# Two-layer graph kernel: ScalarE's share of the mask moved to another tile and place, strip ends spread, opening loads on another queue

### Which function is being tuned?

```python
# x: 8192 x 64, adj: 8192 x 8192 (f32, about 0.2% non-zero, diagonal set)
h = relu(layernorm(x))
x = x + concat([h, adj @ h / (adj.sum(1, keepdims=True) + 1)]) @ W.T      # layer 0
h = relu(layernorm(x))
support = h @ weight
mask = (adj != 0)
rank = cumsum(mask, axis=1); deg = rank[:, -1:]                           # layer 1
k = minimum(deg, 100)
pos = rank - (deg - k)
w = mask * where(pos > 0, 0.5 ** (k - pos), 0)
x = x + w @ support + bias
```

### What was edited?

OWN_TILE goes from 3 to 0, so that ScalarE makes the first tile's mask. Its place in ScalarE's program moves: find_zeros(n + 2) stood between the two ranks of group n's first tile; now find_zeros(n + 3) stands after the third tile's codes and the counts (fetch_before). It waits for only the first tile of the ring slot's old group. The strip end's steps are put at later groups, with x1_mix cut in two; strip 5 has 8 direct groups in place of 10; at the last group of a strip the direct products come before the next layer-0 product; and the nine opening loads are issued by ScalarE's queue, not by SyncE's.

```diff
-OWN_TILE = GROUP - 1
+OWN_TILE = 0
-DIRECT_GROUPS = (0, 2, 4, 6, 8, 10, 10, 12)
+DIRECT_GROUPS = (0, 2, 4, 6, 8, 8, 10, 12)
 # sync
-            load_x(0) ... load(0) ... load(3)
 # tensor
-            end_at = {(0, 0): [end_agg], (4, 0): [end_h1t], (4, 2): [end_support], (4, 3): [end_own]}
+            end_at = {(0, 0): [end_agg], (5, 2): [end_h1t], (6, 0): [end_support], (6, 2): [end_own]}
                     if opens:
                         rank(n, k, 1)
+                        for t in waiting:
+                            direct(t)
                     if n + 1 < total:
                         l0(n + 1, k)
...
-                    for t in waiting:
-                        direct(t)
+                    if not opens:
+                        for t in waiting:
+                            direct(t)
 # scalar
-                    act.wait_ge(rank_done, 2 * GROUP * (n - RING + 1))
-                nc.scalar.activation(mask[:, n % RING, OWN_TILE, :], adj[:, n % SLOTS, OWN_TILE * STRIP:],
+                    act.wait_ge(rank_done, 2 * (GROUP * (n - RING) + OWN_TILE + 1))
+                nc.scalar.activation(mask[:, n % RING, OWN_TILE, :], adj[:, n % SLOTS, OWN_TILE * STRIP:(OWN_TILE + 1) * STRIP],
-            end_at = {(0, 1): [partial_copy], (0, 2): [rank_v_copy], (3, 0): [x1_std], (4, 1): [h1t_copy],
-                      (4, 3): [support_hi], (5, 1): [support_lo, own_copy]}
+            end_at = {(0, 1): [partial_copy], (0, 2): [rank_v_copy], (4, 0): [x1_std], (5, 2): [h1t_copy],
+                      (6, 1): [support_hi], (7, 1): [support_lo, own_copy]}
+            load_x(0) ... open_load(0) ... open_load(3)
             find_zeros(1)
             piece_std(2)
+            find_zeros(2)
...
                     relu(n, k, 0)
-                    if k == 0 and n + 2 < total:
-                        find_zeros(n + 2)
                     relu(n, k, 1)
...
                     if (k, 1) == fetch_at and n + 2 < total:
                         fetch_before(n + 2)
+                    if k == 2 and 3 <= n + 3 < total:
+                        find_zeros(n + 3)
 # vector
-                nc.vector.tensor_scalar(mask[:, n % RING, 0:OWN_TILE, :].rearrange("p k i -> p (k i)"),
-                                        adj[:, n % SLOTS, 0:OWN_TILE * STRIP], 0.0, None, ALU.not_equal
+                nc.vector.tensor_scalar(mask[:, n % RING, OWN_TILE + 1:, :].rearrange("p k i -> p (k i)"),
+                                        adj[:, n % SLOTS, (OWN_TILE + 1) * STRIP:], 0.0, None, ALU.not_equal
+            end_at = {0: [x1_scale], 1: [x1_mix], 2: [x1_centre], 3: [x1_var], 4: [h1_part], 6: [residue]}
-                if s and g == 0:
-                    x1_mix(s - 1)
... (groups 0 to 4: x1_mix, x1_centre, x1_var, h1_part, residue)
+                for part in end_at.get(g, []) if s else []:
+                    part(s - 1)
```

More of the change, by code:

```diff
@@ L293, in _ @@
         def _(sp):
[L294 to L309, removed]
             def put_before(n):
@@ L398, in _ @@
             pool.wait_ge(fills, 2)
-            for half, value, base in ((0, 0.0, -GROUP), (1, 1.0, -OWN_TILE)):
+            for half, value, base in ((0, 0.0, -OWN_TILE - 1), (1, 1.0, -OWN_TILE)):
                 rows = steps_z[:, half, :].rearrange("p (c q) -> p c q", c=2)
@@ L686, in _, with open_load, load_x @@
         def _(act):
+            def open_load(n):
+                act.dma_start(adj[:, n % SLOTS, :], adj_groups[n]).then_inc(adj_in[n % SLOTS], 16)
+            def load_x(q):
+                t0, t1 = pieces[q]
+                act.dma_start(x_all[:, t0:t1, :], x_t[:, t0:t1, :]).then_inc(x_in[q], 16)
             def fetch_before(n):
@@ L795, in _ @@
             x_std_at = {(1, 2): 3, (2, 2): 4}
+            load_x(0)
+            load_x(1)
+            load_x(2)
+            open_load(0)
+            load_x(3)
+            open_load(1)
+            load_x(4)
+            open_load(2)
+            open_load(3)
             piece_squares(0)
@@ L1016, in degree, with x1_scale @@
                 nc.vector.reciprocal(st[:, 10, 0:TILES], st[:, 9, 0:TILES]).then_inc(r_ready, 1)
-            def x1_mix(e):
+            def x1_scale(e):
                 dve.wait_ge(lin_done, e + 1)
@@ L1025, in x1_mix @@
                 step(nc.vector.tensor_tensor(t_a[:], e1_ps[:].rearrange("p (t f) -> p t f", f=F), per_tile(10), ALU.mult))
+            def x1_mix(e):
                 settled()
@@ L1133, in _ @@
             e_last = strips - 1
-            end_late = {1: [x1_mix, x1_centre, x1_var], 5: [h1_part], 9: [residue]}
+            end_late = {1: [x1_scale, x1_mix, x1_centre, x1_var], 5: [h1_part], 9: [residue]}
             def sums_out(s):
```

### What did one profiled run look like?

One profiled execution on the slowest core, in us unless ns is written; L12 is line 12 of the kernel. 1 busy time (PEld: TensorE's weight loads), 2 busy tenths in 40 slices (PEclk: granted clock), 3 DMA queues, 4 the chain that ended last, 5 costly groups with the idle time before them and its releaser, 6 DMA issues.

```text
span 1188.6 us, 18132 instructions
## 1 busy us (share of the span) xinstructions
PE 1120.2 (94%) x7135; PEld 479.7 (40%) x7149; DVE 980.6 (83%) x570; ACT 904.2 (76%) x1172; POOL 50.5 (4%) x76
## 2 busy tenths in 40 slices
PE   3899999999999999999999999999999999999998
PEld 1433343334334433443344344444444444444443
DVE  7399889998987899789977987798778887877876
ACT  2678768887787778777887888778877788787863
POOL 2000000000000000000000000000000000010000
PEclk9999989999999999999999999999999999999999
DMA  8599979997998699769976987779767874587772
GB/s 353 195 369 387 381 279 362 391 380 286 347 383 331 252 346 395 282 239 349 378 262 254 341 309 275 273 285 336 281 253 253 336 266 183 216 284 271 282 275 89
DMA packets 46179, 356.77 MB, mean 300 GB/s; under 512 B 7504, under 2 KB 8528, under 8 KB 29712
## 3 DMA queue, kind: packets, MB, share of 16 engines
q10 hardware_dynamic: 28800, 299.91, 67.1%
q1 hardware_dynamic: 15072, 51.75, 12.0%
q0 software_dynamic: 2224, 3.97, 1.1%
HBM read 312.57 MB, written 41.94 MB: 298 GB/s over the span
## 4 chain that ended last, share of the span: by engine, by line
PE 66%; DVE 19%; ACT 6%; issue 5%; ACTq 2%; DMA 1%; POOL 0%; DVEq 0%; SPq 0%; POOLq 0%
PE l L483 22%; PE rank L461 10%; DVE deg_acc L990 10%; PE part L499 7%; PE tot L446 7%; PE rank L660 5%; PE part L660 5%; DVE mask L976 4%; ACT code L729 3%; PE part L461 2%; PE e L520 1%; PE e L545 1%; ACTq L736 1%; ACT mask L702 1%; ACT w_direct L724 1%
## 5 line engine op out<-in xcount | busy, mean ns | idle before, releaser
L483 PE MATMUL l<-adj,h_all 128*64 128x512 f32 x2048 | 529.7, 596 | 2.4 <-ACT neigh_t L748 2.4
L990 DVE TENSOR_TENSOR deg_acc<-deg_acc,adj 128x4096 f32<-128x4096 f32 x117 | 516.9, 4418 | 0.0
L976 DVE TENSOR_SCALAR mask<-adj 128x3072 bf16<-128x3072 f32 x128 | 225.3, 1760 | 99.6 <-PE rank L461 78.3
L461 PE MATMUL rank<-mask,here 128*64 128x512 bf16 x1264 | 245.2, 385 | 28.9 <-ACT code L729 20.8
L724 ACT ACTIVATE w_direct<-rank 128x512 int16<-128x512 f32 x312 | 181.0, 598 | 51.3 <-PE rank L461 45.4
L729 ACT ACTIVATE code<-rank 128x1024 uint8<-128x1024 f32 (+1 forms) x184 | 166.6, 911 | 55.4 <-PE rank L461 54.3
L483 PEld LDWEIGHTS l<-adj,h_all 128*64 128x64 f32 x2048 | 146.7, 137 | 79.3 <-issue 11.9
L461 PEld LDWEIGHTS rank<-mask,here 128*64 128x64 bf16 x1264 | 73.1, 109 | 225.7 <-issue 78.3
L702 ACT ACTIVATE mask<-adj 128x1024 bf16<-128x1024 f32 x128 | 135.1, 1056 | 2.3 <-DMA adj<-adj_t 2.3
L499 PE MATMUL part<-w_direct,support 128*64 128x512 bf16 x832 | 125.0, 379 | 0.0
L729 ACT ACTIVATE code<-part,rank_bias 128x1024 uint8<-128x1024 f32 x68 | 75.9, 1116 | 46.7 <-PE part L461 46.7
(11 more groups left out here) (158 smaller groups left out, 846.5 us busy)
## 6 DMA issues: line engine op xcount, KB each, us to landing
adj<-adj_t ACTq DMA_DIRECT2D x124, 2048.0 KB, 9.0
codes<-code ACTq DMA_DIRECT2D x76, 512.0 KB, 11.0
adj<-codes SPq DMA_DIRECT2D x42, 512.0 KB, 4.9
adj<-adj_t SPq DMA_DIRECT2D x4, 2048.0 KB, 17.2
mask<-codes SPq DMA_DIRECT2D x16, 512.0 KB, 5.1
code<-codes SPq DMA_DIRECT2D x9, 512.0 KB, 4.7
deg_acc<-codes SPq DMA_DIRECT2D x9, 512.0 KB, 4.4
mask<-before SPq DMA_DIRECT2D x256, 4.0 KB
```

The source lines that it names most:

```text
L461: ins = nc.tensor.matmul(bank[rows, chunks[c]], matrix[:, rows], mask[:, n % RING, k, chunks[c]], start=True, stop=True, skip_group_check= ...
L483: ins = nc.tensor.matmul(l0_ps[halves[c], :], h_all[:, place(tau), :], adj[:, n % SLOTS, cols], start=tau == 0, stop=True, skip_group_chec ...
L976: nc.vector.tensor_scalar(mask[:, n % RING, 0:OWN_TILE, :].rearrange("p k i -> p (k i)"), adj[:, n % SLOTS, 0:OWN_TILE * STRIP], 0.0, None ...
L990: nc.vector.tensor_tensor(deg_acc[:], deg_acc[:], adj[:, n % SLOTS, :], ALU.add).then_inc(deg_added, 1)
```

### How fast was the old version?

| quantity | value |
|---|---|
| time, median of 3 runs (lowest to highest) | 1190.34 us (1189.45 to 1192.12) |
| profiled execution: its time, its span | 1190.37 us, 1188.6 us |
| busy: TensorE, VectorE, ScalarE | 94%, 83%, 76% of the span |
| a stored group away from a strip's end, by the chain of waits (82.14 to 88.84 us) | 6.70 us |
| a direct group away from a strip's end, by the chain of waits (722.97 to 730.72 us) | 7.75 us |
| median landing of a 2 MB load, 70 to 140 us (stored groups) | 10.5 us |
| the same, 560 to 640 us (mostly direct groups) | 8.4 us |

### Faster or slower?

Slower: a run takes 0.72% more time than it did.

The changed kernel takes 1199.82 us (median; 1195.75 to 1201.69) where the kernel before took 1190.6 us (1189.45 to 1192.12): a ratio of 1.0072, 95% interval 1.0043 to 1.0101. It is slower by 9.2 us. The profiled execution was its quickest, 1195.75 us with a span of 1193.9 us, so the traces account for 5.3 us (1193.9 - 1188.6); TensorE's clock, told at the end, bears on the rest.

A forecast was written before the change was run, and what follows sets the result against it. Two limits were taken to alternate: the full DMA at 397 GB/s in stored groups, TensorE in direct groups. The terms, 11 - 12 + 3.5 + 5 - 1, gave some 6 us faster: 1184 us, range 1170 to 1199.

The forecast's parts named there:

- Direct groups: Mask between counts and fourth tile's code: next group's first rank waits some 0.25 us; 50 groups lose 12 us.
- Strip ends: Seven strips whose VectorE steps crowd into five groups; spread, estimated 0.7 us each, 5 us gained.
- A strip's first group: First group of each strip: no term of its own in the sum, so no loss claimed there.
- Stored groups: Mask leaves the first code; DMA keeps most of the gain: 0.15 us from each of some 75 groups, 11 us gained.
- Opening: First counts land behind loads in SyncE's queue, rank starts after 3.24 us idle; loads in another queue: 3.5 us gained.
- Two direct groups made stored: Two groups turned from direct to stored save about 2.5 us, cost about 3.5 us in last stage: 1 us lost.
- The route to slower: DMA gives stored groups nothing, loads late for mask, direct groups lose 0.25 to 0.4 us: about 1199 us; slower 0.25.

### Why was the prediction wrong?

The forecast was 6 us faster, 1184 us in a range of 1170 to 1199 us; measured were 1199.8 us, 9.2 us slower. **The main cause** is ScalarE's 1.05 us mask, put between the counts and the fourth tile's code. In direct groups and in each strip's first group TensorE comes to the rank that needs this code done before ScalarE is through with it, and waits. With the mask put back to its old place in these groups alone, and all the rest as changed, the kernel took 1182.9 us, 16.9 us less and 0.9928 of the kernel before; with the mask's move alone on the kernel before, it took 1204.4 us.

The loss in direct groups was in the prediction's sum. **What failed are two other terms.** The strip ends, put at 5 us gained, gained nothing and probably cost about 2 us; a strip's first group, put at nothing, lost 1.0 us in each of seven strips, some 4 us of the time. Together that is about 11 of the nearly 16 us between forecast and measurement. Another 2 to 3 us go with the runs' lower clock (last section); the rest is not assigned to a term.

Term by term:

- **Direct groups, 12 us lost (50 of 0.25 us): right in mechanism and nearly in size.** A plain direct group went from 7.75 to 8.09 us, 0.34 us. Not all 50 have it in full: with the mask put back there alone, the last six strips were 10.5 us shorter in the trace, and the kernel took 1187.1 us.
- **A strip's first group: missing from the sum.** The prediction counted it, as far as its text tells, among the 75 stored groups. But its codes are made by halves with one rank buffer, and another step of ScalarE, the copy of w_v once for each strip (0.66 us), already stood between the counts and the fourth code. With the mask in the same place TensorE waits 1.62 us instead of 0.77 us, and the group takes 7.99 us instead of 6.99 us, in seven strips. Putting the mask back there too gave a further 4.2 us by the medians (1187.1 to 1182.9), 3.7 us in the trace of six strips, since a third of a microsecond of each 1.0 us comes back later in the strip.
- **Strip ends, 5 us gained: wrong.** That was an estimate with no row behind it. In the fourth strip the four groups over which the steps' cost fell took 7.74, 9.91, 6.06 and 6.70 us before, 30.4 us, and now 6.63, 7.21, 8.08 and 8.72 us, 30.6 us. The wait for VectorE moved out of one group, but TensorE's strip-end products now fall into two later ones. With the steps put back the kernel took 1196.7 us, at the same mean clock some 2 to 3 us less than the changed kernel. The reading that these products used to fill idle time that the stored groups no longer have fits the traces, but was not tested by itself.
- **Stored groups, 11 us gained: the sum right, by luck, since two errors cancel.** The prediction let the DMA hold the gain to 0.15 us in each of 75 groups, since 2.5 MB at 397 GB/s take 6.6 us. The 397 GB/s was what the groups of before asked for, not what the DMA could do (it moved 413 GB/s in the changed kernel's): plain stored groups went from 6.70 to 6.33 us, 0.37 us, as the count of ScalarE's work alone had it (6.3 to 6.4 us). But only some 30 groups are plain, which makes, as an estimate, 30 x 0.37 = 11 us.
- **Opening, 3.5 us gained: about right, as far as the runs can tell.** The first rank started 3.4 us sooner (26.04 against 29.40 us), as said. Then the totals waited 3.58 us for VectorE's mask, 2.63 us before. With the loads back in the old queue the kernel took 1.5 us more by the medians, 1201.4 us, and 4 to 5 us more in the runs at mean clocks of 0.995 and 0.996.
- **Two direct groups made stored, 1 us lost: right as far as it shows.** The last stage took 178.2 instead of 174.7 us, the 3.5 us foretold; and within the changed kernel a strip with 8 direct groups takes 2.2 us less than one with 10 (128.0 against 130.2 us), near the 2.5 us foretold.

The traces show 5.3 us: 4.9 us gained up to the third strip's first counts (258.7 against 263.6 us), 6.7 us lost in the six strips behind it, 3.5 us lost in the last stage. Without the mask's two bad places those six strips would have gained 750.3 - 742.7 = 7.6 us. The route to slower that the prediction named, direct groups that lose 0.25 to 0.4 us, was the one that came. That its time (1199 us) was met is luck: its other half, stored groups that gain nothing, did not come, and it counted a gain from the strip ends and no loss in the first groups. The prediction had worked out the loss in the direct groups from the rows, and set it off in part against an estimate without rows.

The Trainium skill, "Perfetto Trace Analysis", section "Identifying the Most-Contended Engine", says that with 16 DMA engines their occupancy misleads. This case agrees: the DMA share was 1.00 at 392 GB/s in 90 to 105 us before and 1.01 at 413 GB/s after.

### What carries over to other kernels?

When work moves within an in-order engine, do the count anew for every kind of group, the first of each strip included: ask which result the bounding engine needs next and what now stands ahead of it. The same 1.05 us gained 0.37 us where it left one code and cost 0.34 or 1.0 us where it came before another; choosing its place by group kept the gain without most of the loss (1182.9 us). A term that is only an estimate of smoother work should not be allowed to outweigh a loss that was counted out from rows.

### What did the runs show of the hardware?

**A full DMA was not full.** Two windows of the kernel before, then the same two of the changed kernel: stretch, length, busy us of TensorE's matmuls, its weight loads, VectorE, ScalarE and GpSimd (instructions in brackets), TensorE's granted clock, DMA share, GB/s.

```profile
90.00:105.00 15.00, 14.10 (x90) 5.01 (x88) 13.78 (x6) 12.57 (x14) 0.00 (x0) 1.00 1.00 392
105.00:120.00 15.00, 14.01 (x90) 5.20 (x92) 13.78 (x5) 12.07 (x14) 0.00 (x0) 1.00 1.02 394
...
90.00:105.00 15.00, 14.77 (x100) 5.75 (x96) 14.49 (x5) 13.27 (x16) 0.00 (x0) 1.00 1.01 413
105.00:120.00 15.00, 14.37 (x94) 5.45 (x92) 14.23 (x7) 13.32 (x15) 0.00 (x0) 1.00 1.02 418
```

At about the same DMA share, 1.00 to 1.02, the kernel before moved 392 and 394 GB/s, the changed kernel 413 and 418 GB/s. The share tells that something was under way, not how much more could be. The Trainium skill, "DMA: Bandwidth & Descriptors", section "Specifications", gives some 358 GB/s as a core's limit to HBM and 435 GB/s as the fabric's; on this one core the traffic to and from HBM went past the former and stayed under the latter.

**TensorE's clock after a wait.** In the kernel with the mask put back after direct and first groups, the windows around a long wait of TensorE for VectorE's mask (columns as above, the clock third from the end):

```profile
45.00:50.00 5.00, 1.43 (x10) 0.45 (x8) 3.42 (x5) 1.47 (x3) 0.00 (x0) 0.81 0.45 166
50.00:55.00 5.00, 5.00 (x20) 1.74 (x18) 0.00 (x0) 2.07 (x3) 0.00 (x0) 0.51 0.15 30
55.00:60.00 5.00, 4.26 (x30) 1.55 (x28) 3.93 (x7) 4.69 (x6) 0.00 (x0) 1.00 0.88 336
```

TensorE was busy 1.43 of 5 us, the clock fell to half, 1.2 GHz, and came back while it worked. In the first profile of the changed kernel the same two windows show 0.83 and 0.83, in the second one, where TensorE was busy 2.14 of the first 5 us, 1.00 and 1.00: the same program loses the clock for a longer or a shorter time, or not at all. The Trainium skill, "TensorE: Matmul & The Clock Gate", part 1, gives the same two levels, 1.2 GHz for an idle array and 2.4 GHz for a busy one, and calls the point of change run-variable; the trace agrees with its 0.51 beside 1.00.

The changed kernel's eight runs follow their mean clock: 1193.58 us at 0.998, 1195.75 at 0.996, 1197.09 at 0.995, 1198.99 and 1199.48 at 0.994, 1199.34 and 1200.29 at 0.993, 1201.69 at 0.992. At 0.995 the kernel before took 1190.2 to 1191.3 us in ten runs, which puts the change itself nearer to 6 or 7 us (by its one run at 0.995); the rest of the 9.2 us goes with the clock of the runs. That the long waits near 45 us and at the first strip's end set this difference is likely: in every profile of these kernels the clock is 1.00 from 264 to 1010 us, and before that 0.97 in the runs with a mean of 0.993 or 0.994, 0.98 or 0.99 in those with 0.995 to 0.998. No profile of a 1200 us run of the changed kernel shows it outright.
